# An expert's gate and up products: high tokens against high and low weights in one product of 512 columns

## The diff under test

The high tokens of a chunk multiply the high and the low weights side by side in one product of 512 columns, into both halves of a PSUM bank. The low tokens still multiply the high weights alone, 256 columns, into the first half. ScalarE copies the second half to a tile in SBUF (256 columns), VectorE adds the first half to it, and silu and the product with up and share read that tile. In the order of the engines, ScalarE's silu and VectorE's product for the expert move behind the split of the next tokens. The waits follow from this: the bank is free for the next slot after the addition.

```diff
+            def up_expert(s, x, w):
+                at_least(pe, gu_ok, s)
+                for d in range(DC):
+                    if d:
+                        pe.matmul(psum[:, 1, 0:2 * F], x[:, 1, d, :], gate_up(w[:, 0], d), start=False, stop=False)
+                    mm = pe.matmul(psum[:, 1, :], x[:, 0, d, :], w[:, :, d * 2 * F:(d + 1) * 2 * F], start=d == 0, stop=d == DC - 1)
+                    if d == 0:
+                        pe.matmul(psum[:, 1, 0:2 * F], x[:, 1, d, :], gate_up(w[:, 0], d), start=False, stop=False)
+                mm.then_inc(gu_ps[0], 1)
...
-                up(0, s, xT_r[:, f % 2], ew_r[f % 2])
+                up_expert(s, xT_r[:, f % 2], ew_r[f % 2])
...
             def silu(kind, s):
+                if kind == 0:
+                    act.wait_ge(gu_ok, s + 1)
+                    act.activation(gu[:, 0:F], gu[:, 0:F], ACT.Silu).then_inc(silu_ok[0], 1)
+                    return
...
+            def gate_up_part(s):
+                act.wait_ge(gu_ps[0], s + 1)
+                at_least(act, hT_ps[0], s)
+                act.activation(gu[:, :], psum[:, 1, 2 * F:4 * F], ACT.Copy).then_inc(gu_part, 1)
...
-                silu(0, s)
+                gate_up_part(s)
                 if f:
                     hidden_high(1, s - 1)
                 if more:
                     tokens_high(s + 1, f + 1)
+                silu(0, s)
...
+            def gate_up_sum(s):
+                dve.wait_ge(gu_part, s + 1)
+                dve.tensor_tensor(gu[:, :], psum[:, 1, 0:2 * F], gu[:, :], ALU.add).then_inc(gu_ok, 1)
...
-                    dve.scalar_tensor_tensor(hb[:, kind], psum[:, 1 + kind, F:2 * F], share[:, f % 2:f % 2 + 1], sg[:, kind],
+                    dve.scalar_tensor_tensor(gu[:, F:2 * F], gu[:, F:2 * F], share[:, f % 2:f % 2 + 1], gu[:, 0:F],
                                              ALU.mult, ALU.mult).then_inc(h_ok[kind], 1)
...
-                hidden(0, s, f)
+                gate_up_sum(s)
                 if f:
                     hidden_low(1, s - 1)
                 if more:
                     tokens_low(s + 1, f + 1)
+                hidden(0, s, f)
+                if more:
                     routing_share(s + 1, f + 1)
                     expert_low(s + 1, f + 1, DOWN, edn_high, edn_low)
```

More of the change, by code:

```diff
@@ L228, in build @@
             h_r = sb("h_r", [P, 2, 2, P], F32R, middle)
-            hb = sb("hb", [P, 2, F], phase=middle)
-            sg = sb("sg", [P, 2, F], phase=middle)
+            hb = sb("hb", [P, F], phase=middle)
+            sg = sb("sg", [P, F], phase=middle)
+            gu = sb("gu", [P, 2 * F], phase=middle)
             ysb = sb("ysb", [P, 2, D], phase=middle)
@@ L294, in build @@
         sw_high, sw_low = sem("sw_high"), sem("sw_low")
+        gu_part, gu_ok = sem("gu_part"), sem("gu_ok")
         gu_ps, silu_ok, h_ok, hT_ps, hT_high, hT_low = ([sem(f"{n}_moe"), sem(f"{n}_shared")] for n in (
@@ L802, in silu @@
             def silu(kind, s):
-                act.wait_ge(gu_ps[kind], s + 1)
-                at_least(act, h_ok[kind], s)
-                act.activation(sg[:, kind], psum[:, 1 + kind, 0:F], ACT.Silu).then_inc(silu_ok[kind], 1)
+                if kind == 0:
+                    act.wait_ge(gu_ok, s + 1)
+                    act.activation(gu[:, 0:F], gu[:, 0:F], ACT.Silu).then_inc(silu_ok[0], 1)
+                    return
+                act.wait_ge(gu_ps[1], s + 1)
+                at_least(act, h_ok[1], s)
+                act.activation(sg[:, :], psum[:, 2, 0:F], ACT.Silu).then_inc(silu_ok[kind], 1)
+            def gate_up_part(s):
+                act.wait_ge(gu_ps[0], s + 1)
+                at_least(act, hT_ps[0], s)
+                act.activation(gu[:, :], psum[:, 1, 2 * F:4 * F], ACT.Copy).then_inc(gu_part, 1)
             def hidden_high(kind, s):
@@ L1089, in transpose_hidden @@
                 at_least(pe, hT_low[kind], s)
-                pe.transpose(psum[:, 3 + kind, 0:P], hb[:, kind, :], ident[:, :]).then_inc(hT_ps[kind], 1)
+                pe.transpose(psum[:, 3 + kind, 0:P], gu[:, F:2 * F] if kind == 0 else hb[:, :], ident[:, :]).then_inc(hT_ps[kind], 1)
             def down_expert(y, f):
@@ L1496, in routing_share @@
                                          ALU.is_equal, ALU.mult, accum_out=share[:, f % 2:f % 2 + 1]).then_inc(share_ok, 1)
+            def gate_up_sum(s):
+                dve.wait_ge(gu_part, s + 1)
+                dve.tensor_tensor(gu[:, :], psum[:, 1, 0:2 * F], gu[:, :], ALU.add).then_inc(gu_ok, 1)
             def hidden(kind, s, f):
                 dve.wait_ge(silu_ok[kind], s + 1)
-                at_least(dve, hT_ps[kind], s)
+                if kind == 1:
+                    at_least(dve, hT_ps[1], s)
                 if kind == 0:
                     dve.wait_ge(share_ok, s + 1)
-                    dve.scalar_tensor_tensor(hb[:, kind], psum[:, 1 + kind, F:2 * F], share[:, f % 2:f % 2 + 1], sg[:, kind],
+                    dve.scalar_tensor_tensor(gu[:, F:2 * F], gu[:, F:2 * F], share[:, f % 2:f % 2 + 1], gu[:, 0:F],
                                              ALU.mult, ALU.mult).then_inc(h_ok[kind], 1)
                 else:
-                    dve.tensor_tensor(hb[:, kind], psum[:, 1 + kind, F:2 * F], sg[:, kind], ALU.mult).then_inc(h_ok[kind], 1)
+                    dve.tensor_tensor(hb[:, :], psum[:, 2, F:2 * F], sg[:, :], ALU.mult).then_inc(h_ok[kind], 1)
             def hidden_low(kind, s):
```

## The program it belongs to

```python
logits = (flat @ Wr.T).reshape(b, t, E) + 0.5 * dom[:, None, :]
_, topk_idx = jax.lax.top_k(logits + router_bias, K)     # 4 of 64 experts
...
g = jnp.einsum('nd,edf->enf', flat, Wg)                  # D = 512, F = 128
u = jnp.einsum('nd,edf->enf', flat, Wu)
h = jax.nn.silu(g) * u
hw = h * combine.T[:, :, None]
out = jnp.einsum('enf,efd->nd', hw, Wd)
for i in range(Sg.shape[0]):                             # 2 shared experts, 512 wide
    sh = jax.nn.silu(flat @ Sg[i]) * (flat @ Su[i])
    out = out + sh @ Sd[i]
```

## Baseline

| | before |
|---|---|
| time, median of 3 runs | 1128.42 us (1127.9 to 1128.59) |
| time of the profiled execution | 1126.6 us |
| its span | 1124.8 us |
| TensorE matmuls busy | 1091.4 us (97%) |
| TensorE weight loads busy | 889.7 us (79%) |
| VectorE busy | 911.3 us (81%) |
| ScalarE busy | 892.5 us (79%) |
| TensorE's share of the chain that ended last | 83% |
| mean granted TensorE clock | 0.991 |

### Profiler output for the unedited kernel

One profiled execution on the slowest core, in us unless ns is written; L12 is line 12 of the kernel. 1 busy time (PEld: TensorE's weight loads), 2 busy tenths in 40 slices (PEclk: granted clock), 3 DMA queues, 4 the chain that ended last, 5 costly groups with the idle time before them and its releaser, 6 DMA issues.

```text
span 1124.8 us, 23298 instructions
## 1 busy us (share of the span) xinstructions
PE 1091.4 (97%) x7090; PEld 889.7 (79%) x7090; DVE 911.3 (81%) x1754; ACT 892.5 (79%) x1591; POOL 341.0 (30%) x348
## 2 busy tenths in 40 slices
PE   6999998999999999999999999999979999999998
PEld 4787887889999999999999999999955555555555
DVE  7779998797888788788878878887866877888877
ACT  4786998877777777777777777777769999999997
POOL 2000013333233333333333333333207888700000
PEclk9999999899999999999999999999989999999999
DMA  9813055889888988888898888889759999901401
GB/s 360 262 54 95 23 204 188 329 290 308 301 285 286 307 288 265 324 304 278 286 309 282 286 307 299 277 291 309 269 174 212 163 154 164 140 19 48 142 1 38
DMA packets 97408, 250.92 MB, mean 223 GB/s; under 512 B 11600, under 2 KB 32208, under 8 KB 96976
## 3 DMA queue, kind: packets, MB, share of 16 engines
q1 hardware_dynamic: 77904, 195.77, 50.6%
q0 software_dynamic: 19456, 54.54, 20.0%
HBM read 190.96 MB, written 59.31 MB: 222 GB/s over the span
## 4 chain that ended last, share of the span: by engine, by line
PE 83%; ACT 8%; issue 3%; DVE 2%; DMA 1%; ACTq 0%; DVEq 0%
PE psum L937 69%; PE psum L1077 5%; PE psum L1165 4%; ACT ph L905 3%; PE psum L1090 2%; ACT pf L903 2%; DMA sraw<-wshared 1%; PE psum L980 1%; PE psum L1168 0%; DVE sw_r L1479 0%; ACT osb L893 0%; PE psum L1191 0%; ACT v_r L883 0%; DVE pl L1591 0%; ACT bits L649 0%
## 5 line engine op out<-in xcount | busy, mean ns | idle before, releaser
L1474 DVE TENSOR_TENSOR ew_r<-eraw,ew_r 128x512 fp32r<-128x512 f32 (+1 forms) x256 | 245.2, 958 | 74.1 <-ACT ew_r L780 63.2
L937 PE MATMUL psum<-ph,v_r 128*65 128x512 f32 (+3 forms) x640 | 218.5, 390 | 0.4
L1591 DVE TENSOR_TENSOR pl<-pf,ph 128x1024 fp32r<-128x1024 f32 (+1 forms) x160 | 176.2, 1117 | 52.4 <-ACT ph L905 49.4
L780 ACT ACTIVATE ew_r<-eraw 128x512 fp32r<-128x512 f32 (+1 forms) x256 | 215.9, 843 | 2.8 <-issue 2.8
L937 PE MATMUL psum<-ew_r,xT_r 128*128 128x256 f32 x1536 | 215.9, 290 | 0.3 <-DVE xT_r L1484 0.3
L544 POOL COPY idx_now<-table 128x1 uint32 (+1 forms) x128 | 76.4, 597 | 460.9 <-DVE chosen L1495 329.0
L937 PE MATMUL psum<-sw_r,xst_r 128*128 128x256 f32 x1536 | 215.6, 290 | 0.4
L937 PEld LDWEIGHTS psum<-ew_r,xT_r 128*128 128x128 f32 x1536 | 192.5, 192 | 12.3 <-DVE xT_r L1484 0.5
L937 PEld LDWEIGHTS psum<-sw_r,xst_r 128*128 128x128 f32 x1536 | 192.2, 191 | 1.5 <-DVE sw_r L1479 1.4
L546 POOL DMA_INDIRECT xg<-xn_dram,idx_now x128 | 139.7, 1092 | 99.5 <-POOL idx_now L544 96.1
L810 ACT ACTIVATE h_r<-psum 128x128 fp32r<-128x128 f32 x256 | 71.1, 278 | 121.7 <-PE psum L1090 121.7
(11 more groups left out here) (169 smaller groups left out, 1597.2 us busy)
## 6 DMA issues: line engine op xcount, KB each, us to landing
eraw<-wexperts SPq DMA_DIRECT2D x128, 768.0 KB, 6.2
y_dram<-ysb SPq DMA_DIRECT2D x128, 256.0 KB, 5.3
sraw<-wshared SPq DMA_DIRECT2D x8, 768.0 KB, 7.2
v_dram<-vals SPq DMA_DIRECT2D x4, 1040.0 KB, 4.6
vraw<-v_dram SPq DMA_DIRECT2D x8, 520.0 KB, 7.3
reg_b<-x SPq DMA_DIRECT2D x4, 1024.0 KB, 9.5
xn_dram<-reg_b SPq DMA_DIRECT2D x4, 1024.0 KB, 6.7
xT_dram<-xnT SPq DMA_DIRECT2D x16, 256.0 KB, 4.0
```

Of the source, the lines that this page charges most:

```text
L780: act.activation(ew_r[f % 2][:, 0, cols], eraw[:, f % 4, cols], ACT.Copy).then_inc(done, 1)
L937: mm = pe.matmul(dst, lhs[a], rhs[b], start=first and n == 0, stop=last and n == 2)
L1474: dve.tensor_tensor(ew_r[f % 2][:, 1, cols], eraw[:, f % 4, cols], as_f32(ew_r[f % 2][:, 0, cols]), ALU.subtract).then_inc(done, 1)
L1591: dve.tensor_tensor(pl[:, n % 4, :, o:CH], pf[:, n % 4, :, o:CH], as_f32(ph[:, n % 4, :, o:CH]), ALU.subtract).then_inc(p_low, 1)
```

## Measured

The kernel now needs 0.8% more time.

The kernel after takes 1135.57 us in the median of four runs (1134.58 to 1138.44) against 1128.16 us before (1125.59 to 1128.59): 7.4 us slower, ratio 1.008 with an interval of 1.0064 to 1.0097. The time lies outside the predicted range of 1119 to 1134.

What follows compares the result with a forecast made beforehand. The prediction took TensorE to bound the expert loop: 10 us saved by fewer products, less 5 at tile ends, 2 and 0.8 in the first eight steps, made 2.4 us faster, 1126 us, range 1119 to 1134.

Steps and rivals of the forecast that it cites:

- TensorE bounds the loop, and the change shortens its row of products: Expert loop: TensorE's products run back to back; twelve become eight with as many columns, if the other engines keep up.
- Four products fewer save 20 ns each, 80 ns a step and 10 us in all: TensorE's expert products: each carries some 20 ns of its own; four fewer save 80 ns a step, about 10 us over 128.
- the other terms (5 and 2 us lost): Predicted losses: about 5 us at 15 tile ends, and about 2 us from VectorE's addition in the first eight steps.
- ScalarE's copy and VectorE's addition (0.35 us) fit in a plain step: Plain step: the copy partly replaces ScalarE's wait; VectorE's 0.35 us addition fits its 0.66 and 0.38 us waits for ScalarE.
- The 0.15 us of room foreseen at the transpose: End of TensorE's step: the transpose waits for the later gate-times-up product, with some 0.15 us of room.
- VectorE, with the tile's two output additions and no wait left, holds TensorE 0.35 us at each tile's end, 5 us in all: At 15 tile ends VectorE adds the shared output, two operations of 0.69 us; TensorE stands about 0.35 us, 5 us total.
- The first eight steps lose 2 us to the longer VectorE work and 0.8 us of the gain: First eight steps, filled by shared-weight splits of 1.75 us each: the addition costs about 2 us, and 0.8 us gain is lost.
- The sum, 10 less 5, 2 and 0.8, 2.4 us faster: Whole kernel: 10 us saved, 5, 2 and 0.8 given back, giving 2.4 us faster, 1126 us.
- The strongest way to the slower side, 0.85 us at each tile's end and 1133 us: Late gate-times-up holds the transpose 0.85 us per tile end, 13 us in all; with first steps 1133 us; slower overall 0.31.

## Review

### Why the prediction was wrong

**The main cause of the slowdown** is that the hidden rows of a slot are now made late, and that in the first steps they are made in a ring of waits. The change moves silu and gate times up behind the split of the next tokens. With that order alone, the twelve products kept and nothing added, the kernel took 1132.27 us against 1127.76: 4.5 us slower, where the whole change costs 7.4. The rows then come some 0.1 us before TensorE's transpose, the last product of a step, instead of 1.0 to 1.6 us before it. In most steps that is enough. Where TensorE's loop jumps back to its start, it is not: the first weights of the next slot follow 0.72 us after the rows, and 0.36 us where no jump lies between. Before, the rows were ready 1.3 us ahead of these weights, so the jump was hidden. Now the step at each of the 13 jumps takes 0.37 us longer with the order alone and 0.5 us longer with the whole change, in which the rows come later still: 6.6 us in all. The jump is not the whole of it: with TensorE jumping at every second tile's end only, an end without a jump still cost 0.39 us.

The first eight steps add 4.1 us in the trace. With the order alone they took 47.05 us, as before the change (46.96); and with silu freed of its wait for the added addition the kernel with the whole change took 3.3 us less: most of this loss is that wait. The ends without a jump add 0.4 us, and the shorter products take some 2.5 us off in the hundred plain steps. That makes 8.6 us, against the 8.5 us by which the loop is longer in the traces; the medians of the whole kernel differ by 7.4.

Point by point:

- *TensorE bounds the loop, and the change shortens its row of products:* held. Plain steps stayed back to back and got shorter.
- *Four products fewer save 20 ns each, 80 ns a step and 10 us in all:* this is the step that failed most, in size. The measured saving is 0.025 us a step, some 2.5 us over the hundred plain steps. With 2.5 in place of 10, the other terms (5 and 2 us lost) would have given 4.5 us slower: this term turned the sign. The prediction divided 1.52 us, from the recorded start of the first product to that of the next group, by twelve. The first product of the group is recorded as started while the transpose before it still runs, 0.02 us after it and for 0.36 us instead of 0.28. In the chain of waits, which counts from the end of the transpose, twelve products take 1.44 us and the eight of the change 1.41. A product of 256 columns costs 0.118 to 0.120 us and one of 512 costs 0.233 us, so a product carries at most some 7 ns of its own here, not 20.
- *ScalarE's copy and VectorE's addition (0.35 us) fit in a plain step:* held. The addition took 0.42 us by its record, VectorE kept idle time, and plain steps showed no wait. The 0.15 us of room foreseen at the transpose was about right too: 0.11 us was left.
- *VectorE, with the tile's two output additions and no wait left, holds TensorE 0.35 us at each tile's end, 5 us in all:* the place was nearly right, the mechanism half. Measured are 0.5 us at each of the 13 ends with a jump, in idle time that lies ahead of the two additions. It comes from the late rows and the jump together, and the prediction had no jump in it. With TensorE's loop jumping only at every second tile's end, an end without a jump cost 0.39 us: 0.15 us in the step ahead of the additions, and 0.24 us in the step behind them, where TensorE waits for gate times up. That second part is the predicted wait; that the two together come near 0.35 us is in part luck. At the ends with a jump, VectorE's lateness is covered by the idle time.
- *The first eight steps lose 2 us to the longer VectorE work and 0.8 us of the gain:* the loss was 4.1 us and of another kind. The silu now waits for VectorE's addition, the shared weights' split on ScalarE comes behind that silu, the shared silu behind the split, and VectorE waits for the shared silu before it can split, too. With silu reading a constant tile instead, at the same place and of the same size, the eight steps fell from 51.1 to 47.06 us, and the kernel took 3.3 us less. These steps also wait for transfers of the shared weights, before and after, so single steps scatter. (The 0.8 us of lost gain is too much by the prediction's own figure: eight steps of 80 ns are 0.64 us.)
- *The sum, 10 less 5, 2 and 0.8, 2.4 us faster:* with these rounded terms it is 2.2 us. The slip is small beside the gain that wasn't there.
- *The strongest way to the slower side, 0.85 us at each tile's end and 1133 us:* it named the late gate-times-up product, and that direction came true. Its 1133 us lies near the measured 1135.57 us partly by luck: a loss at the ends that is too large (13 us, where some 7 us was measured) stands against a gain of 10 us, where some 2.5 us was measured.

The traces have 0.36 us more with the jump than without: 0.72 us in all five kernels in which the rows come late, against 0.36 us at the ends without one. This fits what the Trainium skill, "Runtime: NRT & Kernel Launch", section "Instruction fetch mechanics", says of jumps, that branching breaks the sequential fetch of instructions. Whether it is the fetch, or the evaluation of the loop's registers, no run here tells apart. The Trainium skill's "Advanced Engine Details and Errata", section "Control Flow Timing", gives about 108 ns for a compare-and-branch; what the jump adds here is three times that.

### What to carry to other kernels

Cost a product by the chain of waits or by the distance between products of one row, never by a whole group's time over its count: here the record of the first product began early, and 1.52 us stood for 1.44. A result that is "just in time" for the last product of a loop's body can be late if the loop jumps there. Here the jump was free while the rows were ready 1.3 us ahead, and cost 0.4 to 0.5 us when they came 0.1 us or less ahead of the transpose, so leave more room at that wait than at others. And when an operation of one engine is fed by another that it used to run ahead of, follow the ring through both queues in the fullest steps, not only the busy time: here one such wait cost some 3 us in the first steps.

### What the runs showed of the hardware

- From the end of gate times up, which releases TensorE's last wait in a step, to the next slot's first weight load it takes 0.72 us across the loop's jump (0.71 to 0.75 in the five kernels here in which the rows come late) and 0.36 us without it, with twelve products of 256 columns as with the mixed eight. ScalarE's loop shows idle time of 0.20 to 0.21 us without a releaser at its own jump, before and after.
- A product of 512 columns cost 0.233 us and two of 256 cost 0.240 us at a granted clock of 1.00, each weight load hidden behind the product before: between these widths the number of products hardly mattered.
